# Reordering attention's end and the expert mixture in a fused two-layer gated kernel

**Profiler page.** The page is one execution under the profiler, slowest core; times in us unless marked ns, Lnnn a source line. Parts: engine busy times, 40 slices in busy tenths (PEclk is TensorE's granted clock), DMA queues, the critical chain, the costliest instruction groups (busy, mean ns, idle before and its releaser), DMA issues.

```text
span 252.9 us, 4935 instructions
## 1 busy us (share of the span) xinstructions
PE 228.3 (90%) x1718; PEld 186.3 (74%) x1718; DVE 171.6 (68%) x486; ACT 138.3 (55%) x440; POOL 76.3 (30%) x116
## 2 busy tenths in 40 slices
PE   0877999999999989899999998899799897989995
PEld 0554488898898866678888886677688686867884
DVE  2788999436451487675777666786787797786553
ACT  2476773564483667876766767756562323623220
POOL 4123584001210037354655534243443013000000
PEclk9999999999999999999999999999979999999999
DMA  6980000000000600000000000002000000000101
GB/s 215 370 324 1 3 0 1 3 0 0 3 0 0 187 3 1 4 3 0 3 0 1 3 1 3 0 3 95 3 0 1 3 0 0 3 1 0 41 3 41
DMA packets 3084, 8.36 MB, mean 33 GB/s; under 512 B 610, under 2 KB 1012, under 8 KB 3060
## 3 DMA queue, kind: packets, MB, share of 16 engines
q1 hardware_dynamic: 2772, 7.72, 8.6%
q10 hardware_dynamic: 288, 0.33, 0.4%
HBM read 7.52 MB, written 0.52 MB: 32 GB/s over the span
## 4 chain that ended last, share of the span: by engine, by line
PE 61%; DVE 21%; ACT 8%; issue 5%; POOL 3%; DMA 1%; DVEq 0%; POOLq 0%; ACTq 0%
PE bank L656 9%; PE bank L483 8%; PE bank L485 7%; PE bank L484 7%; PE bank L737 5%; PE bank L710 4%; PE bank L701 4%; PE bank L818 3%; PE bank L724 3%; DVE stats L1223 3%; ACT ctx L1103 2%; DVE kT L1570 2%; DVE xh L1238 2%; DVE kT L1564 1%; POOL rstd L370 1%
## 5 line engine op out<-in xcount | busy, mean ns | idle before, releaser
L941 ACT ACTIVATE tiles<-bank 128x512 f32<-128x512 f32 x34 | 20.8, 612 | 25.3 <-PE bank L485 21.0
L1455 DVE COPY turned_raw<-bank 128x512 f32<-128x512 f32 x32 | 22.0, 687 | 18.1 <-PE bank L710 17.8
L370 POOL TENSOR_TENSOR rstd<-ve,mhalf 128x4 f32<-128x4 f32 x12 | 12.2, 1017 | 56.3 <-DVE ve L1228 56.3
L1115 ACT ACTIVATE kT<-bank,cols 128x512 f32<-128x512 f32 x18 | 12.4, 687 | 29.3 <-PE bank L485 29.3
L483 PE MATMUL bank<-turned,ups 128*128 128x512 f32 x60 | 28.3, 472 | 0.0
L1058 ACT ACTIVATE tiles<-bank,cols 128x512 f32<-128x512 f32 x24 | 16.5, 688 | 20.5 <-PE bank L485 20.2
L656 PE MATMUL bank<-w,tiles 128*128 128x128 f32 x192 | 25.5, 277 | 0.0
L656 PEld LDWEIGHTS bank<-w,tiles 128*128 128x128 f32 x192 | 24.3, 191 | 1.7 <-issue 0.2
L485 PE MATMUL bank<-turned,ups 128*128 128x512 f32 x60 | 23.7, 394 | 0.0
L484 PE MATMUL bank<-turned,ups 128*128 128x512 f32 x60 | 23.5, 392 | 0.0
L1103 ACT ACTIVATE tiles<-bank,nm 128x128 f32<-128x128 f32 x64 | 22.4, 378 | 0.1
(11 more groups left out here) (227 smaller groups left out, 526.8 us busy)
## 6 DMA issues: line engine op xcount, KB each, us to landing
ups_raw<-in_we SPq DMA_DIRECT2D x2, 576.0 KB, 4.7
ups_raw<-in_w SPq DMA_DIRECT2D x1, 768.0 KB, 8.8
w<-in_w SPq DMA_DIRECT2D x1, 768.0 KB, 11.2
late_raw<-in_we SPq DMA_DIRECT2D x1, 576.0 KB, 3.7
xr<-in_x SPq DMA_DIRECT2D x2, 256.0 KB, 4.0
ctx<-in_ctx SPq DMA_DIRECT2D x1, 512.0 KB, 5.7
late_raw<-in_wkT SPq DMA_DIRECT2D x1, 512.0 KB, 6.5
ups_raw<-in_wvT SPq DMA_DIRECT2D x1, 512.0 KB, 9.2
```

Of the source, the lines that this page charges most:

```text
L941: return act.activation(dst, src, ACT.Copy, **kw)
L1455: dve.tensor_copy(pT[s % 2][r], bank[4][:, :]).then_inc(pT_sb, 1)
```

**Old kernel.**

| What | Value |
| --- | --- |
| median of 3 runs | 253.83 us (253.75 to 253.85) |
| profiled execution's own time | 254.81 us |
| its span in the trace | 252.9 us |
| TensorE matmul busy | 228.3 us, 90% |
| VectorE busy | 171.6 us, 68% |
| ScalarE busy | 138.3 us, 55% |
| GpSimd busy | 76.3 us, 30% |
| chain that ended last: TensorE, VectorE, ScalarE | 61%, 21%, 8% |

**Computes.**

```python
x = x + tanh(g_xattn[1]) * _L1_xattn_ref(_layernorm(x), ctx_1024, ...)  # softmax over 1 null key + 128 keys, @ Wo, layernorm
x = x + tanh(g_ffn[1]) * _L1_ffn_ref(_layernorm(x), ...)
# _L1_ffn_ref
scores = softmax(xf @ gate_w.T)                      # 16 experts in 4 groups
# the 2 best groups are kept, of them the 2 best experts; combine = their scores, else 0
h1 = einsum('td,edi->tei', xf, We1) + be1
h3 = einsum('td,edi->tei', xf, We3) + be3
y = einsum('te,ted->td', combine, einsum('tei,eid->ted', silu(h1) * h3, We2) + be2)
z = (silu(xf @ ws1 + bs1) * (xf @ ws3 + bs3)) @ ws2 + bs2
return y + z
```

**Change tried.** In attention's end, the sums of step 14 move ahead of the gate's start on VectorE. The exponential of group 0's gates moves behind step 15's exponentials on ScalarE. Both probability copies of step 15 and the copy of the null probabilities of group 1 move from VectorE to ScalarE. In the mixture, the spread banks of group 0 alternate from tile 2 on (bank 7 is also the one in which attention's output is summed, hence the wait for `o_read`). TensorE's turn of group 1's rows moves behind the spread and the product down of its pass. In pass 10 the product down of tile 8 moves ahead of the turned combine weights of group 1, and the products up of tile 11 come ahead of tile 10's spread.

```diff
-CB_BANK = {1: 4, 2: 4, 3: 7, 4: 4, 5: 7, 6: 4, 7: 7, 8: 4, **{m: 4 for m in range(10, 18)}}
+CB_BANK = {1: 4, 2: 7, 3: 4, 4: 7, 5: 4, 6: 7, 7: 4, 8: 7, **{m: 4 for m in range(10, 18)}}
...
-                    if m == 3:
+                    if m == 2:
                         pe.wait_ge(o_read, 2)
...
             for m in range(1, 20):
-                if 3 <= m < 18:
+                if 3 <= m < 18 and m != 11:
                     moe_up(m)
                 if m == 1:
                     moe_up(2)
-                if m == 5:
-                    moe_rows(1)
                 if m == 6:
                     moe_logits(1)
                 if m == 10:
+                    moe_down(8)
                     moe_weights(1)
-                    moe_down(8)
+                    moe_up(11)
                 if m < 18:
                     moe_spread_weights(m)
                 if m in (2, 11):
-                    pe.wait_ge(*((oT_sb, STEPS) if m == 2 else (g_raw, expert_tiles(7))))
+                    pe.wait_ge(*((oT_sb, STEPS) if m == 2 else (g_raw, expert_tiles(8))))
                 if m == 11:
                     pe.wait_ge(misc_read, len(MISC))
                 if m >= 2 and m != 10:
                     moe_down(m - 2)
+                if m == 5:
+                    moe_rows(1)
...
+            def last_probs_copy(r):
+                s = STEPS - 1
+                act.wait_ge(pT_full, 2 * s + r + 1)
+                act.wait_ge(av_full, s - 1)
+                copy(pT[s % 2][r], bank[4][:, :]).then_inc(pT_sb, 1)
...
                 if 1 <= k <= STEPS:
                     probabilities(k - 1)
+                if k == STEPS:
+                    act.wait_ge(misc_read, misc_uses("lg_0"))
+                    act.activation(ex[:, :, :], sh[:, :, :], ACT.Exp).then_inc(ex_ready, 1)
                 if k >= 3:
                     attended_out(k - 3)
...
-                if k == 15:
-                    act.wait_ge(misc_read, misc_uses("lg_0"))
-                    act.activation(ex[:, :, :], sh[:, :, :], ACT.Exp).then_inc(ex_ready, 1)
+                if k == STEPS + 1:
+                    last_probs_copy(0)
+                    last_probs_copy(1)
                 if k >= 16:
                     silu(k - 16)
...
+            act.wait_ge(misc_full, misc_uses("p0_1"))
+            copy(p0T, bank[5][0:HEADS, :]).then_inc(misc_read, 1)
             attended_out(STEPS - 1)
             high_part(0)
             output_copy(1)
...
-                if 2 <= k < STEPS + 1:
+                if 2 <= k < STEPS:
                     sums(k - 2)
...
-                if k >= 2:
+                if 2 <= k < STEPS + 1:
                     probs_copy(k - 2, 0)
...
-                if k >= 2:
+                if 2 <= k < STEPS + 1:
                     probs_copy(k - 2, 1)
...
                 if k == 15:
+                    sums(STEPS - 2)
                     gate_start(0)
...
-            null_probs(1)
             gate_experts(0)
```

**Estimate beforehand.** The prediction took TensorE and VectorE to set the time by turns over the last 70 us. Its three stage gains summed to 2.1 to 3.6 us, giving 250.9 us, range 249.8 to 252.5.

**Outcome.** The kernel now needs 0.68% less time.

The kernel after takes 252.25 us (median of 4 runs, 252.11 to 252.32) against 253.84 us before (median of 4, 253.75 to 254.8). The ratio is 0.9932, 95% interval 0.9915 to 0.9949: 1.6 us faster. The profiled execution after took 252.31 us, with a span of 250.4 us, so the spans of the two traces differ by 2.5 us, 0.9 us more than the medians.

The account below looks back on a forecast made before the run.

Parts of the forecast that it names:

- attention's end: Last attention steps up to the mixture: earlier sums and copies on ScalarE gain 1.0 to 1.9 us, all on the path.
- The low clock: Attention's end: eight projection matmuls took 1.91 us, an estimated 0.8 us above usual; more is won if this goes.
- Sums ahead: Attention's end: GpSimd's scaling starts about 0.9 us earlier, TensorE's 1.03 us wait mostly goes; gates' exponential about 1 us later.
- The three copies: Attention's end: with them on ScalarE, VectorE reaches the combine weights about 4 us earlier and they no longer hold TensorE.
- Group 1's rows later: Group 0's mixture: fills TensorE's 1.37 us wait, next spread some 1.1 us earlier, VectorE's 0.77 us wait goes.
- Start of group 1: Pass 10: tile 11's up matmuls leave the gap between spreads; new bank wait about 1 us, net gain 0.3 to 0.6 us.
- the prediction's way to a slower end: Low clock returns in the new wait, costing about 2 us, attention's gain lost: about 254.8 us; chance of slower 0.04.
- Nothing given back afterwards: From the start of group 1 to the end TensorE is the path, so nothing is given back.
- group 0's mixture: Mixture's first group: later turn of group 1's rows gains 0.8 to 1.1 us; the other spread bank alone gives little.

**Why the prediction was right in direction and range, and 1.3 us short.**

The main cause of the gain is two separate reorderings that each shorten a stretch on the path: turning group 1's rows later in the mixture, and taking three copies off VectorE at attention's end. The mixture's part alone made the kernel 0.87 us faster and attention's part alone 0.66 us, of 1.6 us. The prediction said 250.9 us (2.9 us gained), range 249.8 to 252.5; 252.25 us lies inside. But 1.6 us is less than the 2.1 us at the low end of the prediction's own sum: the margin of the range held the result, not its terms. Step by step:

- **The low clock, mis-sized.** In the one profiled execution that the prediction was read from, TensorE's granted clock fell to 0.66 between 183 and 188 us. The prediction read there a projection of 1.91 us, an estimated 0.8 us over its usual time, and counted 1.0 to 1.9 us for attention's end, more if the low clock went. The stage gave 0.76 us in the traces with the clock held, and 0.66 us when changed alone. The fall was not in the usual execution: when the kernel before was run again, 2 of 10 executions had it, at about 1 us more, and in a profile without it the same projection took 1.06 us. A median does not see what a minority of executions pays.
- **Sums ahead: right, and mostly given back.** Moving step 14's sums ahead lets GpSimd's scaling start 1.0 us earlier, and TensorE's wait of 1.03 us ahead of the turn is gone. But the next turn waits 1.18 us for VectorE's copy behind the later gates' exponential, where it waited 0.35 us before (in the profile of the kernel before with the clock held). Counted from the same earlier copy of VectorE (step 13's second, at 180.49 and 180.72 us), that second turn starts after 4.90 us (185.39 less 180.49), against 5.15 us (185.87 less 180.72): 0.25 us is left of about 1. The prediction named this loss but put no number on it.
- **The three copies: right that TensorE stops waiting, too large in how early.** With three copies moved from VectorE to ScalarE, the combine weights were expected about 4 us earlier on VectorE and no longer to hold TensorE. With the clock held in both traces they come 2.9 us earlier: counted from the same copy as above, after 12.30 us (192.79 less 180.49) against 15.19 us (195.91 less 180.72). Only a part of that is on the path: with the copies put back on VectorE, TensorE waited 0.31 us for the weights and the kernel lost 0.48 us.
- **Group 1's rows later: right in size, wrong in one row.** The forecast was 0.8 to 1.1 us, with little from the alternating spread banks. Turning the rows later, alone and with the clock held, took 252.95 to 253.41 us, like the whole mixture change at 252.94 us, against 253.80 us. That VectorE's wait of 0.77 us for the spread would go was wrong: with the move alone it is 1.05 us, because VectorE's product ahead of the wait starts 1.09 us sooner (213.55 against 214.64) while the spread, with the logits still ahead of it, starts only 0.81 us sooner (214.83 against 215.64). TensorE's 1.37 us were to be filled; the move fills them, and the alternating banks open them again.
- **Start of group 1: missed.** 0.3 to 0.6 us were forecast for tile 11's up products ahead of the first spread. With that order undone the kernel took 252.18 us, the same. The step that failed is the size of the new wait: the prediction had about 1 us, VectorE's work of tile 10. That work is two products, 0.75 and 0.69 us, and both come after the weights' low part, so the second spread starts 1.67 us after the first (227.99 less 226.32). With the up products between the spreads it was 1.72 us (228.06 less 226.34). That the low clock might return in this wait was the prediction's way to a slower end; it did not, the granted clock is 1.00 from 214 to 232 us.
- **Nothing given back afterwards: right.** From the combine weights of group 1 to VectorE's products of the output it is 23.21 us before (clock held) and 23.20 us after.

Taken at the middle of each range, the prediction's sum is 2.85 us, about 1.25 us above what was measured: 0.7 us of that at attention's end (1.45 against 0.76), 0.1 in group 0's mixture (0.95 against 0.84) and 0.45 at the start of group 1 (0.45 against 0.01). How the 0.7 us divide between the clock that was not there to win back and the loss that had no number, the prediction's one range for the stage does not tell.

**What to carry to other kernels.**

Compare the profiled execution's own time with the median before costs are read from its rows: here it was 1 us above, and a row from that stretch (1.91 us for work that usually takes 1.06) entered the sum. When work is taken out from between two instructions, add up everything that still has to happen between them on the other engines; if that is as long, nothing is gained. A wait that is filled or left open is no measure by itself: compare when the work behind it starts.

**What the runs showed that was not expected.**

The fall of TensorE's clock comes and goes between executions of one kernel. Executions with a mean granted clock of 0.993 or less were 2 of 10 when the kernel before was run again, 5 of its 39 further executions, 1 of 10 with the mixture's part alone, and 5 of 10 with only group 1's rows turned later; why that last share is higher is open, as its edit acts only at about 210 us. In the three profiles that show the fall it lies in the same stretch, 183 to 188 us, with 0.66 granted. The Trainium skill, "TensorE: Matmul & The Clock Gate", Part 1 under "What's actually happening", calls the number of matmuls that run at the low level run-variable for the same kernel at its start; here a stretch in the middle of the kernel varies from one execution to the next. With the new end of attention alone none of 10 executions had the fall, nor had any of the 11 others counted here with that end (4 of the kernel after, 4 with pass 10 put back, 3 with the copies put back). That the new order prevents it is likely from this, but not shown.

Several of VectorE's small gate operations take longer while GpSimd multiplies. Timeline of before, where GpSimd was busy from 182.57 to 184.61 us:

```profile
182.92 0.77 DVE L1518 TENSOR_TENSOR pb<-ex,g4r 128x64 f32<-128x64 f32 x1
...
183.72 0.96 DVE L1519 TENSOR_TENSOR sc<-pb,rows 128x64 f32<-128x64 f32 x1
```

The same operations after, where GpSimd's multiplication had ended:

```profile
184.04 0.22 DVE L1530 TENSOR_TENSOR pb<-ex,g4r 128x64 f32<-128x64 f32 x1
...
184.29 0.22 DVE L1531 TENSOR_TENSOR sc<-pb,rows 128x64 f32<-128x64 f32 x1
```

Together 1.73 us became 0.44 us, and so the copy behind them came no later (184.55 against 184.72 us) although the exponential ahead of them came 1.1 us later. The Trainium skill, "GPSIMD Engine Reference", section 1 (Specifications), states that GpSimd's interfaces to SBUF, the on-chip memory, are shared with VectorE, with contention for VectorE's instructions that have two SBUF inputs or run in a two-port performance mode. These two have two inputs, and the rows agree: GpSimd ran two multiplications of 1.04 us, and each of VectorE's two operations ended within 0.1 us of the end of one. A 128x8 copy of the kernel after, with one input, was slow beside GpSimd too: it took 0.86 us beside the multiplications of 187.36 to 189.40 us, and 0.17 us without them. Whether it ran in such a mode no run here shows.

```profile
187.57 0.86 DVE L1515 COPY want<-top 128x8 f32<-128x8 f32 x1
...
191.85 0.17 DVE L1515 COPY want<-top 128x8 f32<-128x8 f32 x1
```

Nor did any run take GpSimd's work away by itself.
